# Scores of two heads in 64-row tiles, over two accumulating passes, with a loop hint and a new order table

## The chip, the cores and the metric

One Trainium2 chip, one of its cores. The metric is device time in microseconds (us) from the first to the last instruction of one launch. Engines are written as the profile writes them: PE is TensorE (PEld its weight loads), DVE VectorE, ACT ScalarE, POOL GpSimd, SP SyncE, which here issues every DMA.

## The reference, cut to what matters

```python
x = x + tanh(g_xattn) * attention(layernorm(x), ctx)        # 16 batches, 512 queries, 1601 keys, 16 heads of 16
x = x + tanh(g_ffn) * expert_attention(layernorm(x))        # the same with 512 keys; q, k, v, o weights get
                                                            # a low-rank part chosen per batch by a gate
```

Each attention is `softmax(q k^T) v` per head. The kernel runs it as two stages, "cross" over all 16 batches and then "expert" over all 16.

## The kernel before, in words

**Precision by parts.** A q or k value in f32 is split into three bf16 parts; six products of parts (TERMS) are summed by stacking them as 6 x 16 = 96 contraction rows. Three more rows carry the negated row maximum in three bf16 parts against ones in k. The stacks `qst` and `kst` are filled by DMAs through DRAM (L504 to L508): SP waits for the parts (L479), writes them out (L482), waits until they have landed (`parts_in_dram`), and `fill` reads them back. Heads go in groups of four (G = 4 groups, J = 4 heads j).

**Two uses of a stack.** The *maxima* (`max`, word `x` in the table) use the first 64 rows alone: two heads lie at partitions 0 and 64, and two matmuls of 64 rows (L592) go to two banks; DVE reduces each bank of 128 queries x 512 keys to a maximum (L885). The *scores* (`S`, word `s`) use the whole stack, 99 or 128 rows (KROWS), one head at a time: one matmul to one bank (L648), one exponential of ACT (L757) into `prob`. Four PV matmuls of 32 columns, f32 (`p`, L707), take the four heads of one key tile.

**Order.** There are 13 key tiles in cross (4 in expert), so a batch of cross has 208 `s`, 104 `x`, 52 `p`; expert has 64, 32 and 16. ORDER is a table written out in full: one word per step of TensorE in one loop iteration, and the digits behind a letter name the PSUM bank, out of a pool of seven, that this step fills. TensorE takes the steps strictly in that order, and waits in front of each one until its banks are free (`bank_free`). Each other engine goes through the same table and does its share in that order. Words also stand for projections (`q`, `k`, `v`; `w` is the expert weights), head copies (`h`), transposes (`o`, `a`, `X`), output (`O`), maxima into the stack (`r` on DVE, `M` on PE and ACT) and layernorm statistics (`t` on DVE). The table is software pipelined: `q`, `k`, `v`, the later `x` and the last `M` work for batch b + 1; `X` and `t` for b + 2; the first two `p`, the first `o`, `a` and `O` for b - 1.

**Loops.** `over_batches` runs body(0), a hardware loop over batches 1 to 13 (12 taken back edges), then body(14) and body(15) unrolled, in each stage. Body(14) and body(15) have no `X` and `t`.

**What POOL does, in order, within an iteration of expert:** residual, `pack_v` of group 1, the split of q (L434 to L443), `pack_v` of group 2 (L1056, which waits until the PV steps of group 0 are done), the split of k, a copy, `pack_v` of group 3, the layernorm of batch b + 2 (L1035 to L1043). In cross, k comes in four pieces, and `pack_v` of group 3, which waits for the PV steps of group 1, stands directly ahead of the layernorm whose result `X` transposes (L663).

Of the kernel before, what the change touches and what calls it, by code (L numbers as in the profile page):

```python
# [41 lines left out]
G, J = 4, 4  # L42
# [13 lines left out]
KROWS = [99, 128]  # L56
FILL_DMAS = 6
# [12 lines left out]
        x24 x01 p s3 s5 s6 s2 p x30 x54 s1 s6 h q2 s0 s1 x46 x35 p x62 x10 s3 s4 q5 x62 x13 s4 s0 s5 s6 p x01  # L70
        x25 s3 s6 k4 x30 x26 s1 s5 s4 k3 s0 s6 x14 x52 p p x60 x35 s4 s1 o2 s6 s4 s0 s1 s3 s5 s6 r p p x42 x51
        s3 s0 s6 s4 p x30 x52 s1 s6 s4 s3 p x16 x04 s5 s2 s3 k1 s0 s2 s4 s6 x35 p x30 x42 s5 s6 s1 k3 M1 x20 x45
        x36 p p t s2 s0 s1 s5 s4 s3 s2 s6 p p h x10 x43 x52 s6 s1 k0 x31 s5 s4 s6 a2 s0 x35 x14 p s6 s3 s2 s0 s5
        x16 p x23 x10 s4 s6 s5 s2 p x46 x13 s0 s5 s2 s4 p x16 x50 x23 p s1 a6 s4 s5 s1 s0 s6 k2 r x30 x41 x56 p
        s2 s0 s3 k4 s1 x05 s3 s2 s6 s4 s0 s1 x35 p p x05 x23 s1 s4 s6 s0 p x15 x62 x43 M0 O1 s5 s6 s2 s0 s4 s5
        s3 s6 s1 p p x40 x23 x65 p p s4 s0 x21 x36 s5 X4 s2 s0 s5 o1 s4 s3 s2 s6 v0 s3 s4 x21 h x65 s3 s0 s4 s2
        p x16 x30 x45 p s1 s6 s2 s3 p x41 x20 x65 p p s3 s4 s1 s2 s0 s3 s6 v5 s4 s2 o3 s0 s1 s4 s5 s2 s6 x03 p
        x45 x10 s2 s3 s6 p r p p x21 x30 x46 M5 v2 s0 s3 s1 s4 s5 s0 s6 v3 s1 s0 s2 s5 x64 x13 p p x12 x45 x60 p
        s1 s2 v3 s2 s5 x04 x61 s2 s3 s5 s0 p x46 x52 h s3 s1 s0 s4 p x13 x56 s0 s4 s1 s2 s3 s0 X5 s4 x16 p x23
        x01 s5 s6 s4 s2 p x35 x60 p p x65 x34 s2 s1 s0 v6 s5 s1 s2 s3 s0 x54 p x16 x52 s3 s4 s0 s1 p x36 x50 s4  # L80
        r s2 o1 s3 s4 s6 s2 s5 s0 O3 s4 s2 s1 s5 x06 x34 p p x13 x62 s0 s4 s5 v1 s3 x40 s6 s5 s2 v1 M3 s4 x62
        x15 p p x36
    """,
    False: """
        x12 p p h x45 x60 s3 s2 o1 s4 s3 w5 x62 s3 t s4 w0 s1 s5 s3 s6 s4 s1 q2 x35 x46 s1 s0 s2 p r p x40 x51
        x63 q2 k4 M0 x21 x65 s4 k3 x26 x10 x45 p s2 a3 s1 s6 a2 s0 s4 s3 p h r x65 x01 s2 O4 s3 M2 x60 x51 s3 O4
        s2 s0 x35 x16 p p x25 x41 s3 s0 w6 s3 s5 s0 s2 o4 s3 s1 s5 s6 r p p h x12 x03 x45 v6 s2 v0 s1 x24 x56 s3
        X0 X1 s3 x42 o0 H5 s1 s3 s6 M5 s4 s1 l2 s3 p p p s4 s6 s1 s0 s3 p h x65 x14 s0 s2 w3 g0 s5 s6 s2 c o1 s0
        s4 s5 s6 s3 s2 p r p x14 x63 s5 M0
# [6 lines left out]
class Uses:  # L96


    def __init__(self, plans, members):
        self.loc, self.total = {}, {}  # L100
        for kind, ops in plans.items():
            n, places = 0, {}
            for op in ops:
                if op[0] in members:
                    places[op] = n
                    n += 2 if op[0] == "max" else 1
            self.loc[kind], self.total[kind] = places, n
        self.per_iter = self.total["mid"]
# [39 lines left out]
class Stage:  # L148
# [45 lines left out]
    def order(self):  # L194
# [8 lines left out]
            "s": [(("S", s // self.nk, s % self.nk, j), 0) for s in range(steps) for j in range(J)],  # L203
# [64 lines left out]
def run_stage(nc, st, sems, x_in, x_out, ctxT, w, stacks, tag):  # L268
# [8 lines left out]
    with ctx:  # L277
# [19 lines left out]
        kst = sb("kst", [128, G, J, st.keys], BF16)  # L297
        qst = sb("qst", [128, G, J, T], BF16)
        vs = sb("vs", [128, NK, C])
        vp = [sb(f"vp{i}", [128, NK, VPAD]) for i in range(2)]  # L300
        prob = [sb(f"prob{i}", [128, J, T]) for i in range(NPROB)]
# [146 lines left out]
        def _(sp):  # L448
# [49 lines left out]
            def fill(b, g):  # L498


                if not (isinstance(b, int) and b == 0):
                    sp.wait_ge(tile_full, last_score(b, g) + 1)
                for stack, src in ((qst, qd), (kst, kd)):
                    sp.dma_start(stack[0:96, g, 0:2, :], src[2 * g].rearrange("s d h n -> (s d) h n"))\  # L504
                        .then_inc(fill_done[g], 16)
                    sp.dma_start(stack[64:128, g, 2:4, :], src[2 * g + 1, 0:4].rearrange("s d h n -> (s d) h n"))\
                        .then_inc(fill_done[g], 16)
                    sp.dma_start(stack[0:32, g, 2:4, :], src[2 * g + 1, 4:6].rearrange("s d h n -> (s d) h n"))\  # L508
                        .then_inc(fill_done[g], 16)

            def last_score(b, g):

                if isinstance(b, int):
                    return tiles.at(b - 1, ("S", g, NK - 1, J - 1))

                return tiles.base(b) + (tiles.loc["mid"][("S", g, NK - 1, J - 1)] - tiles.per_iter)
# [6 lines left out]
            for g in range(3):  # L523

                sp.wait_ge(rows_set, 4 * (g + 1))
                fill(0, g)
            sp.wait_ge(rows_set, 4 * G)
# [43 lines left out]
        def _(pe):  # L571
# [7 lines left out]
            def job(where, b, op):  # L579
# [4 lines left out]
                if kind == "max":  # L584
                    _, g, hp, qt, c = op

                    pe.wait_ge(fill_done[g], b * (FILL_DMAS * 16) + FILL_DMAS * 16)
                    several = [qt] if qt is not None else list(range(QT))
                    for i, qt in enumerate(several):
                        for e in range(2):  # L590
                            j, r = 2 * e + hp, 64 * e
                            mm = pe.matmul(psum[banks[e]][:, i * CW[c]:(i + 1) * CW[c]],  # L592
                                           qst[r:r + 64, g, j, 128 * qt:128 * qt + 128],
                                           kst[r:r + 64, g, j, 512 * c:512 * c + CW[c]], start=True, stop=True)
# [42 lines left out]
            def tile_use(where, b, op):  # L637

                bank, kind = psum[st.banks[kind_of(where)][op][0]], op[0]
                bank_free(where, op)  # L640
                if kind == "S":


                    _, g, kt, j = op
                    if kt == 0 and j == 0:
                        pe.wait_ge(tile_done, (tiles.at(where, ("M", g)) if g else tiles.before(where, ("M", 0))) + 1)
                    rows = KROWS[j // 2]
                    mm = pe.matmul(bank[0:KR[kt], :], kst[0:rows, g, j, 128 * kt:128 * kt + KR[kt]],  # L648
                                   qst[0:rows, g, j, :], start=True, stop=True)
                elif kind == "M":  # L650
# [46 lines left out]
            def pv_step(b, s, exps):  # L697
# [8 lines left out]
                for j in range(J):  # L706
                    mm = pe.matmul(heads[32 * j:32 * j + 32, :], vp[g % 2][0:KR[kt], kt, VW * j:VW * j + 32],  # L707
                                   prob[s % NPROB][0:KR[kt], j, :], start=(kt == 0), stop=(kt == NK - 1))
# [16 lines left out]
            def body(b):  # L725
                for op in st.plans[kind_of(b)]:
                    if op[0] != "PV":
                        one(b, st.batch_of(b, op, b), op)
                    else:
                        last = ("S", *divmod(op[1], NK), J - 1)  # L730
                        pv_step(shifted(b, st.turn[op]), op[1], tiles.before(b, last) if st.turn[op] else tiles.at(b, last))

            over_batches(pe, body)
            for op in st.plans["tail"]:
                if op[0] == "PV":
                    pv_step(B - 1, op[1], tiles.at(B - 1, ("S", *divmod(op[1], NK), J - 1)))
# [4 lines left out]
        def _(act):  # L741
# [6 lines left out]
            def tile_use(where, b, op):  # L748
                bank, kind = psum[st.banks[kind_of(where)][op][0]], op[0]
                if kind == "S":  # L750
                    _, g, kt, j = op
                    s = g * NK + kt

                    if j == 0 and not (isinstance(b, int) and b == 0 and s < NPROB):
                        act.wait_ge(pv_done, b * STEPS + s - NPROB + 1)
                    act.wait_ge(tile_full, tiles.at(where, op) + 1)
                    done = act.activation(prob[s % NPROB][0:KR[kt], j, :], bank[0:KR[kt], :], ACT.Exp)  # L757
                    done.then_inc(tile_done, 1)
# [9 lines left out]
                if kind == "M":  # L768
                    g = op[1]
                    seen = bank[:, :].bitcast(BF16).rearrange("p (h q) -> p h q", h=2)  # L770
                    act.activation(qst[32:64, g, 2:4, :], seen[32:64], ACT.Copy)  # L771
                    done = act.activation(qst[96:99, g, 0:2, :], seen[96:99], ACT.Copy)
# [50 lines left out]
        def _(dve):  # L823
# [33 lines left out]
            def job(where, b, op):  # L857
# [17 lines left out]
                if kind == "max":  # L875
                    _, g, hp, qt, c = op
                    for e in range(2):
                        dve.wait_ge(ring_full, n + 1 + e)
                        seen = psum[banks[e]]
                        if qt is not None:  # L880
                            out, seen = mxp[:, QT * hp + qt, 1 - e, c:c + 1], seen[:, 0:CW[c]]
                        else:
                            out = mxp[:, QT * hp:QT * (hp + 1), 1 - e, c]
# [113 lines left out]
        def _(pool):  # L997
# [26 lines left out]
            def fixed_rows(g):  # L1024

                for i, (rows, value) in enumerate(((kst[96:128, g, 0:2, :], 1.0), (qst[32:64, g, 2:4, :], 0.0),
                                                   (kst[32:64, g, 2:4, :], 0.0), (kst[32:35, g, 2:4, :], 1.0))):
                    pool.memset(rows, value).then_inc(rows_set, 1)
                    pool.wait_ge(rows_set, 4 * g + i + 1)
# [176 lines left out]
```

## Time and profile before

| | us |
|---|---|
| median of three runs | 4179.35 (4174.17 to 4179.78) |
| the profiled execution, its own time | 4175.36 |
| its span | 4173.6 |
| start of the last exponential of cross, of the first of expert | 2946.7, 3050.8 |
| PE, DVE, ACT, POOL busy | 3796.1, 3162.7, 2765.1, 1059.4 |

A matmul's end is modelled, and a PE that reads as busy need not be at its peak, so the argument goes by starts of matmuls, by what ends PE's idle time, and by the share of the engines that empty the banks.

### The profile page before, as it was taken

What the parts mean: (1) busy time and instruction counts of PE and PEld (TensorE: products, weight loads), DVE (VectorE), ACT (ScalarE), POOL (GpSimd) and SP (SyncE); (2) the same over time, 40 slices, a digit from 0 to 9 for tenths busy, and PEclk for the clock granted to TensorE, in tenths of its full rate; (3) what the DMA queues carried; (4) which work ended last, traced back from release to release, by engine and by line L of the source; (5) the groups of instructions that cost most, each with busy time, mean ns of one, the idle gap of its engine ahead of it and who ended that gap; (6) DMA issues with size and microseconds to landing.
All of it is one profiled execution on the core that took longest, in us unless ns stands there. A gap on an engine that the chain in (4) does not pass through costs nothing. (4 is left out here: it accounts for less than half of the span.)

```text
span 4173.6 us, 84812 instructions
## 1 busy us (share of the span) xinstructions
PE 3796.1 (91%) x23104; PEld 1495.4 (36%) x23104; DVE 3162.7 (76%) x6141; ACT 2765.1 (66%) x5155; POOL 1059.4 (25%) x1435
## 2 busy tenths in 40 slices
PE   4899999899999999999989999998579999999998
PEld 2233333333333333333333333332234444444443
DVE  5887878777787777878777787886277787878785
ACT  0677676666766667676766767767256766666666
POOL 4312213031121303112131211300234343333330
PEclk7999999999999999999999999999789999999999
DMA  6233324333232433323342332430233333333331
GB/s 178 80 97 77 97 62 125 95 95 94 65 108 59 122 91 95 94 65 109 73 121 81 90 94 65 120 74 1 86 100 116 111 113 113 109 117 106 118 100 60
DMA packets 225801, 393.56 MB, mean 94 GB/s; under 512 B 45698, under 2 KB 123010, under 8 KB 225410
## 3 DMA queue, kind: packets, MB, share of 16 engines
q1 hardware_dynamic: 225410, 388.77, 32.6%
q8 instruction: 194, 3.18, 0.3%
q14 instruction: 197, 1.61, 0.1%
HBM read 217.72 MB, written 170.97 MB: 93 GB/s over the span
## 5 line engine op out<-in xcount | busy, mean ns | idle before, releaser
L885 DVE TENSOR_REDUCE cross_mxp<-cross_bank 128x1 f32<-128x512 f32 (+1 forms) x3328 | 1988.0, 662 | 404.4 <-PE cross_bank L592 390.4
L757 ACT ACTIVATE cross_prob<-cross_bank 128x512 f32<-128x512 f32 (+1 forms) x3328 | 1716.1, 613 | 651.6 <-PE cross_bank L648 647.0
L648 PE MATMUL cross_bank<-cross_qst,cross_kst 99*128 99x512 bf16 (+3 forms) x3328 | 927.6, 393 | 21.6 <-DVE cross_mxp L885 11.0
L707 PE MATMUL cross_heads<-cross_prob,cross_vp 128*32 128x512 f32 x6656 | 856.2, 612 | 0.0
L885 DVE TENSOR_REDUCE expert_mxp<-expert_bank 128x1 f32<-128x512 f32 x1024 | 629.3, 681 | 165.7 <-PE expert_bank L592 160.7
L757 ACT ACTIVATE expert_prob<-expert_bank 128x512 f32<-128x512 f32 x1024 | 543.3, 619 | 269.2 <-PE expert_bank L648 263.8
L592 PE MATMUL cross_bank<-cross_kst,cross_qst 64*128 64x512 bf16 (+1 forms) x4096 | 528.9, 342 | 108.6 <-issue 75.8
L1056 POOL COPY cross_vp<-cross_vs 128x208 f32<-128x208 f32 x256 | 81.9, 365 | 1738.8 <-DVE cross_vs L903 1139.3
L648 PEld LDWEIGHTS cross_bank<-cross_qst,cross_kst 99*128 99x128 bf16 (+3 forms) x3328 | 289.2, 101 | 609.1 <-DVE cross_mxp L885 230.0
L592 PEld LDWEIGHTS cross_bank<-cross_kst,cross_qst 64*128 64x128 bf16 x4096 | 158.0, 94 | 736.2 <-DVE cross_mxp L885 293.2
L648 PE MATMUL expert_bank<-expert_qst,expert_kst 99*128 99x512 bf16 (+1 forms) x1024 | 301.2, 385 | 5.5 <-ACT expert_prob L757 4.1
L707 PEld LDWEIGHTS cross_heads<-cross_prob,cross_vp 128*32 128x32 f32 x6656 | 156.3, 109 | 306.8 <-issue 178.4
L707 PE MATMUL expert_heads<-expert_prob,expert_vp 128*32 128x512 f32 x2048 | 252.1, 604 | 1.6
L592 PE MATMUL expert_bank<-expert_kst,expert_qst 64*128 64x512 bf16 x1024 | 173.4, 408 | 72.7 <-DMA expert_kst<-expert_k 61.2
L621 PE MATMUL cross_bank<-cross_wv,cross_cT 128*128 128x256 f32 (+1 forms) x832 | 207.1, 389 | 13.5 <-DVE cross_vs L903 13.5
L684 PE MATMUL cross_bank<-cross_cT,cross_wk 128*128 128x512 f32 (+1 forms) x512 | 199.9, 520 | 0.0
L621 PEld LDWEIGHTS cross_bank<-cross_wv,cross_cT 128*128 128x128 f32 (+1 forms) x832 | 152.2, 190 | 56.4 <-DVE cross_vs L903 16.4
L903 DVE TENSOR_TENSOR cross_vs<-cross_bank,cross_bv 128x512 f32<-128x512 f32 (+2 forms) x128 | 74.4, 585 | 105.1 <-PE cross_bank L621 103.7
L648 PEld LDWEIGHTS expert_bank<-expert_qst,expert_kst 99*128 99x128 bf16 (+1 forms) x1024 | 89.6, 97 | 159.1 <-ACT expert_prob L757 71.4
L443 POOL TENSOR_TENSOR cross_parts<-cross_rest,cross_parts 128x1024 bf16<-128x1024 f32 (+1 forms) x75 | 134.8, 1798 | 13.5 <-POOL cross_parts L440 13.5
L771 ACT ACTIVATE cross_qst<-cross_bank 32x1024 bf16<-32x1024 bf16 x64 | 65.0, 1015 | 106.3 <-PE cross_bank L654 105.7
L592 PEld LDWEIGHTS expert_bank<-expert_kst,expert_qst 64*128 64x128 bf16 x1024 | 43.3, 94 | 241.3 <-DVE expert_mxp L885 75.3
(168 smaller groups left out, 3208.5 us busy)
## 6 DMA issues: line engine op xcount, KB each, us to landing
cross_k<-cross_parts SPq DMA_DIRECT2D x288, 256.0 KB
cross_kst<-cross_k SPq DMA_DIRECT2D x64, 600.4 KB, 6.6
cross_cT<-in_ctxT SPq DMA_DIRECT2D x16, 1601.0 KB, 13.0
cross_kst<-cross_k SPq DMA_DIRECT2D x64, 400.2 KB, 7.1
cross_q<-cross_parts SPq DMA_DIRECT2D x96, 256.0 KB
expert_q<-expert_parts SPq DMA_DIRECT2D x96, 256.0 KB
expert_k<-expert_parts SPq DMA_DIRECT2D x96, 256.0 KB
cross_kst<-cross_k SPq DMA_DIRECT2D x64, 200.1 KB, 9.1
```

Of the source, the lines that this page charges most:

```text
L443: eng.tensor_tensor(out[:, 2], r, out[:, 1], ALU.subtract).then_inc(split, 1)
L592: mm = pe.matmul(psum[banks[e]][:, i * CW[c]:(i + 1) * CW[c]], qst[r:r + 64, g, j, 128 * qt:128 * qt + 128], kst[r:r + 64, g, j, 512 * c:5 ...
L621: mm = pe.matmul(slot[0:KR[kt], 256 * i:256 * i + 256], cT[:, c, 128 * kt:128 * kt + KR[kt]], wT["v"][:, c, :], start=(c == 0), stop=(c == ...
L648: mm = pe.matmul(bank[0:KR[kt], :], kst[0:rows, g, j, 128 * kt:128 * kt + KR[kt]], qst[0:rows, g, j, :], start=True, stop=True)
L684: mm = pe.matmul(out, wT["k"][:, c, 128 * m:128 * m + 128], cT[:, c, 512 * k:512 * k + CW[k]], start=(c == 0), stop=(c == CC - 1))
L707: mm = pe.matmul(heads[32 * j:32 * j + 32, :], vp[g % 2][0:KR[kt], kt, VW * j:VW * j + 32], prob[s % NPROB][0:KR[kt], j, :], start=(kt == ...
L757: done = act.activation(prob[s % NPROB][0:KR[kt], j, :], bank[0:KR[kt], :], ACT.Exp)
L771: act.activation(qst[32:64, g, 2:4, :], seen[32:64], ACT.Copy)
L885: dve.tensor_reduce(out, seen, AX.X, ALU.max).then_inc(ring_free, 1)
L903: done = dve.tensor_tensor(vs[0:kr, k0:k1, :], slot[0:kr].rearrange("p (b n) -> p b n", n=C)[:, 0:k1 - k0, :], bv[0:kr].unsqueeze(1).broad ...
L1056: last = pool.tensor_copy(vp[g % 2][:, :, VW * j:VW * j + D], vs[:, :, D * (J * g + j):D * (J * g + j + 1)])
```

## The change

Scores go two heads at a time. A stack gets a new index for the half: `stack[64e : 64e+64, g, hp, half, :]`, where half 0 has the first four terms (64 rows) and half 1 the last two and the three rows of the maximum (35 rows). A word `s` now has two banks: four matmuls (two row halves, both heads e), of which the second two add to the first two, and two exponentials. The table has 104 words `s` for cross in place of 208, and 32 in place of 64 for expert. Fills of a group are eight DMAs and not six. The loop is opened with a hint for its back edge. The table of each stage is new.

```diff
-KROWS = [99, 128]
-FILL_DMAS = 6
+FIRST = 4
+HALF_ROWS = [64, 35]
+FILL_DMAS = 8
...
-            with engine.Fori(1, B - 2) as b:
+            with nc.Fori(1, B - 2, engines=[engine.engine], hint_back_edge=True) as b:
...
-                    sp.dma_start(stack[0:96, g, 0:2, :], src[2 * g].rearrange("s d h n -> (s d) h n"))\
-                    sp.dma_start(stack[64:128, g, 2:4, :], src[2 * g + 1, 0:4].rearrange("s d h n -> (s d) h n"))\
-                    sp.dma_start(stack[0:32, g, 2:4, :], src[2 * g + 1, 4:6].rearrange("s d h n -> (s d) h n"))\
+                    for e in range(2):
+                        sp.dma_start(stack[64 * e:64 * e + 64, g, :, 0, :],
+                                     src[2 * g + e, 0:FIRST].rearrange("s d h n -> (s d) h n"))\
+                        sp.dma_start(stack[64 * e:64 * e + 32, g, :, 1, :],
+                                     src[2 * g + e, FIRST:].rearrange("s d h n -> (s d) h n"))\
...
-                    mm = pe.matmul(bank[0:KR[kt], :], kst[0:rows, g, j, 128 * kt:128 * kt + KR[kt]],
-                                   qst[0:rows, g, j, :], start=True, stop=True)
+                    for half in range(2):
+                        for e in range(2):
+                            r = slice(64 * e, 64 * e + HALF_ROWS[half])
+                            mm = pe.matmul(psum[banks[e]][0:KR[kt], :], kst[r, g, hp, half, 128 * kt:128 * kt + KR[kt]],
+                                           qst[r, g, hp, half, :], start=(half == 0), stop=(half == 1))
+                            if half == 1:
+                                mm.then_inc(tile_full, 1)
...
+                    for e in range(2):
+                        act.wait_ge(tile_full, tiles.at(where, op) + 1 + e)
+                        act.activation(prob[s % NPROB][0:KR[kt], hp, e, :], psum[banks[e]][0:KR[kt], :], ACT.Exp)\
+                            .then_inc(tile_done, 1)
```

Of the tables, two stretches, before and after: in cross from the 26th PV step of the batch (the first `p`) to `X`; in expert from the fourth PV step of the batch (the first `p`) to the first `x` of batch b + 1 (the last word):

```
cross before   p s4 s0 x21 x36 s5 X4
cross after    p x04 s21 x63 v5 x21 x40 s63 v5 x34 h s21 x60 p p s54 x61 x23 v0 X1
expert before  p h r x65 x01 s2 O4 s3 M2 x60 x51 s3 O4 s2 s0 x35 x16 p p x25 x41 s3 s0 w6 s3 s5 s0 s2 o4
               s3 s1 s5 s6 r p p h x12
expert after   p x02 x61 h M3 O4 s25 x06 x31 p p x62 s05 x43 o1 O6 s20 s43 x51 p p r x31
```

POOL's memsets of constant rows, ahead of the loops, become two of `kst` per group in place of four.

## Rows read from the trace of the kernel before

**Rows 1.** The page, busy time by engine.
```profile
PE 3796.1 (91%) x23104; PEld 1495.4 (36%) x23104; DVE 3162.7 (76%) x6141; ACT 2765.1 (66%) x5155; POOL 1059.4 (25%) x1435
```

**Rows 2.** Windows: stretch, its length, busy us and count by engine, PEclk, DMA.
```profile
1182.00:1362.00 180.00, 168.48 (x1048) 62.85 (x1050) 139.08 (x254) 123.25 (x233) 38.34 (x47) 0.96 0.34 91
...
1181.00:1199.00 18.00, 11.51 (x65) 2.72 (x56) 8.37 (x16) 6.12 (x12) 4.04 (x8) 0.81 0.85 248
...
1199.00:1217.00 18.00, 18.00 (x104) 6.12 (x104) 16.37 (x30) 11.78 (x23) 11.37 (x8) 1.00 0.34 109
...
1271.00:1289.00 18.00, 13.62 (x81) 5.82 (x80) 8.54 (x16) 10.49 (x21) 4.96 (x11) 0.82 0.73 153
...
1325.00:1343.00 18.00, 17.93 (x120) 6.12 (x119) 16.75 (x29) 13.60 (x27) 0.00 (x0) 1.00 0.01 1
...
3189.00:3259.00 70.00, 65.48 (x396) 29.93 (x396) 55.54 (x127) 48.79 (x90) 27.12 (x43) 0.98 0.34 113
```

**Rows 3.** Timeline around a back edge of cross: start, length, work, idle before.
```profile
1000.80 0.39 PE L592 MATMUL cross_bank<-cross_kst,cross_qst 64*128 64x512 bf16 x2
...
1007.66 1.03 PE L592 MATMUL cross_bank<-cross_kst,cross_qst 64*128 64x512 bf16 x4 [6.46 <-issue]
...
1008.29 2.48 DVE L885 TENSOR_REDUCE cross_mxp<-cross_bank 128x1 f32<-128x512 f32 x4 [5.78 <-PE cross_bank L592]
```

**Rows 4.** Timeline: the output projections of batches 11 to 13 as marks.
```profile
2436.24 1.89 PE L611 MATMUL cross_bank<-cross_wo,cross_attnT 128*128 128x256 f32 x8
...
2536.47 1.95 PE L611 MATMUL cross_bank<-cross_wo,cross_attnT 128*128 128x256 f32 x8
...
2616.57 1.89 PE L611 MATMUL cross_bank<-cross_wo,cross_attnT 128*128 128x256 f32 x8
...
2707.93 1.95 PE L611 MATMUL cross_bank<-cross_wo,cross_attnT 128*128 128x256 f32 x8
...
2780.29 1.89 PE L611 MATMUL cross_bank<-cross_wo,cross_attnT 128*128 128x256 f32 x8
```

**Rows 5.** Timeline of POOL and PE around X.
```profile
1097.61 1.28 POOL L1056 COPY cross_vp<-cross_vs 128x208 f32<-128x208 f32 x4 [9.76 <-PE cross_heads L707]
...
1100.97 2.17 POOL L1043 TENSOR_SCALAR cross_xt<-cross_xt,cross_nmean,cross_rstd 128x256 f32<-128x256 f32 x4 [0.22 <-POOL cross_rstd L1039]
...
1103.19 1.11 PE L663 MATMUL cross_bank<-cross_ident,cross_xt 128*128 128x128 f32 x4 [4.39 <-POOL cross_xt L1043]
```

**Rows 6.** Timeline of PE, POOL and SP in one expert iteration.
```profile
3144.09 1.06 PE L707 MATMUL expert_heads<-expert_prob,expert_vp 128*32 128x512 f32 x8
...
3145.36 0.76 POOL L1056 COPY expert_vp<-expert_vs 128x64 f32<-128x64 f32 x4 [2.51 <-PE expert_heads L707]
...
3147.20 6.42 SPq L482 DMA_DIRECT2D expert_k<-expert_parts  x6
...
3158.08 1.92 PE L707 MATMUL expert_heads<-expert_prob,expert_vp 128*32 128x512 f32 x16
...
3160.95 0.58 SPq L508 DMA_DIRECT2D expert_kst<-expert_k  x1
...
3164.07 1.46 PE L592 MATMUL expert_bank<-expert_kst,expert_qst 64*128 64x512 bf16 x6 [4.07 <-DMA expert_kst<-expert_k]
```

**Rows 7.** Timeline of PE, expert, three runs of matmuls back to back.
```profile
3153.96 0.61 PE L592 MATMUL expert_bank<-expert_kst,expert_qst 64*128 64x512 bf16 x4
...
3154.50 0.61 PE L648 MATMUL expert_bank<-expert_qst,expert_kst 128*128 128x512 bf16 x2
...
3154.95 1.03 PE L633 MATMUL expert_bank<-expert_uc,expert_vw 128*128 128x256 f32 x4
```

**Rows 8.** Groups of instructions by line and form: busy us, mean ns; idle before.
```profile
L885 DVE TENSOR_REDUCE cross_mxp<-cross_bank 128x1 f32<-128x512 f32 x3072 | 1903.3, 682 | 376.9 <-PE cross_bank L592 362.8
...
L757 ACT ACTIVATE cross_prob<-cross_bank 128x512 f32<-128x512 f32 x3072 | 1588.4, 614 | 569.5 <-PE cross_bank L648 566.2
...
L757 ACT ACTIVATE expert_prob<-expert_bank 128x512 f32<-128x512 f32 x1024 | 543.3, 619 | 269.2 <-PE expert_bank L648 263.8
```

More of the change, by code:

```diff
@@ L75 @@
[L75 to L79, printed above, removed]
@@ L202, in order @@
         todo = {
-            "s": [(("S", s // self.nk, s % self.nk, j), 0) for s in range(steps) for j in range(J)],
+            "s": [(("S", s // self.nk, s % self.nk, j), 0) for s in range(steps) for j in range(2)],
             "p": [(("PV", s), -1) for s in range(late, steps)] + [(("PV", s), 0) for s in range(late)],
@@ L296, in run_stage @@
         parts = [sb(f"parts{i}", [128, 3, CC, 512], BF16) for i in range(2)]
-        kst = sb("kst", [128, G, J, st.keys], BF16)
-        qst = sb("qst", [128, G, J, T], BF16)
+        kst = sb("kst", [128, G, 2, 2, st.keys], BF16)
+        qst = sb("qst", [128, G, 2, 2, T], BF16)
         vs = sb("vs", [128, NK, C])
         vp = [sb(f"vp{i}", [128, NK, VPAD]) for i in range(2)]
-        prob = [sb(f"prob{i}", [128, J, T]) for i in range(NPROB)]
+        prob = [sb(f"prob{i}", [128, 2, 2, T]) for i in range(NPROB)]
         hsb = sb("hsb", [128, T])
@@ L590, in job @@
                         for e in range(2):
-                            j, r = 2 * e + hp, 64 * e
+                            r = 64 * e
                             mm = pe.matmul(psum[banks[e]][:, i * CW[c]:(i + 1) * CW[c]],
-                                           qst[r:r + 64, g, j, 128 * qt:128 * qt + 128],
-                                           kst[r:r + 64, g, j, 512 * c:512 * c + CW[c]], start=True, stop=True)
+                                           qst[r:r + 64, g, hp, 0, 128 * qt:128 * qt + 128],
+                                           kst[r:r + 64, g, hp, 0, 512 * c:512 * c + CW[c]], start=True, stop=True)
                             if qt == several[-1]:
@@ L637, in tile_use @@
             def tile_use(where, b, op):
-                bank, kind = psum[st.banks[kind_of(where)][op][0]], op[0]
+                banks, kind = st.banks[kind_of(where)][op], op[0]
+                bank = psum[banks[0]]
                 bank_free(where, op)
                 if kind == "S":
-                    _, g, kt, j = op
-                    if kt == 0 and j == 0:
+                    _, g, kt, hp = op
+                    if kt == 0 and hp == 0:
                         pe.wait_ge(tile_done, (tiles.at(where, ("M", g)) if g else tiles.before(where, ("M", 0))) + 1)
-                    rows = KROWS[j // 2]
-                    mm = pe.matmul(bank[0:KR[kt], :], kst[0:rows, g, j, 128 * kt:128 * kt + KR[kt]],
-                                   qst[0:rows, g, j, :], start=True, stop=True)
-                elif kind == "M":
+                    for half in range(2):
[5 more added lines that the diff above has]
+                                mm.then_inc(tile_full, 1)
+                    return
+                if kind == "M":
                     pe.wait_ge(m_step, b * (5 * G) + 5 * (op[1] + 1))
@@ L729, in body @@
                     else:
-                        last = ("S", *divmod(op[1], NK), J - 1)
-                        pv_step(shifted(b, st.turn[op]), op[1], tiles.before(b, last) if st.turn[op] else tiles.at(b, last))
+                        last = ("S", *divmod(op[1], NK), 1)
+                        done = tiles.before(b, last) if st.turn[op] else tiles.at(b, last)
+                        pv_step(shifted(b, st.turn[op]), op[1], done + 1)
             over_batches(pe, body)
@@ L735, in _ @@
                 if op[0] == "PV":
-                    pv_step(B - 1, op[1], tiles.at(B - 1, ("S", *divmod(op[1], NK), J - 1)))
+                    pv_step(B - 1, op[1], tiles.at(B - 1, ("S", *divmod(op[1], NK), 1)) + 1)
                 else:
@@ L748, in tile_use @@
             def tile_use(where, b, op):
-                bank, kind = psum[st.banks[kind_of(where)][op][0]], op[0]
+                banks, kind = st.banks[kind_of(where)][op], op[0]
+                bank = psum[banks[0]]
                 if kind == "S":
-                    _, g, kt, j = op
+                    _, g, kt, hp = op
                     s = g * NK + kt
-                    if j == 0 and not (isinstance(b, int) and b == 0 and s < NPROB):
+                    if hp == 0 and not (isinstance(b, int) and b == 0 and s < NPROB):
                         act.wait_ge(pv_done, b * STEPS + s - NPROB + 1)
-                    act.wait_ge(tile_full, tiles.at(where, op) + 1)
-                    done = act.activation(prob[s % NPROB][0:KR[kt], j, :], bank[0:KR[kt], :], ACT.Exp)
-                    done.then_inc(tile_done, 1)
+                    for e in range(2):
+                        act.wait_ge(tile_full, tiles.at(where, op) + 1 + e)
+                        act.activation(prob[s % NPROB][0:KR[kt], hp, e, :], psum[banks[e]][0:KR[kt], :], ACT.Exp)\
+                            .then_inc(tile_done, 1)
                     return
@@ L1024, in fixed_rows @@
             def fixed_rows(g):
[L1026 to L1029, printed above, removed]
+                for e in range(2):
+                    pool.memset(kst[64 * e + 32:64 * e + 64, g, :, 1, :], 1.0).then_inc(rows_set, 1)
+                    pool.wait_ge(rows_set, 2 * g + e + 1)
             def layernorm(b):
```

54 lines of the change are left out of this document (28 added, 26 removed).

## The prediction, made before the changed kernel ran

> **What bounds the kernel now.** I read the page first: PE is busy for 91% of the span and DVE for 76% [rows 1], which says only that these two are the candidates, since a pipelined matmul reads as busy beyond its streaming. Next the windows. An iteration of cross takes about 181 us, with 139 us of DVE work and 123 us of ACT in 180 us [rows 2]. Cut into stretches of 18 us it is not even: in two of the good stretches DVE works 16.37 and 16.75 us of 18, over 90%, while in two of them it works 8.37 and 8.54, with the clock at a mean of 0.81 and 0.82 [rows 2]. So the loop is bound by DVE and PE together, and twice per iteration both stand still. The timeline names the two places.
>
> First, the back edge. PE starts a matmul at 1000.80 and the next at 1007.66, after 6.46 us of "issue", that is, waiting for nothing that the profile shows; DVE then idles 5.78 us until PE gives it a bank [rows 3]. PE's next matmuls run partly at 1.2 GHz (18 us at a mean of 0.81 is 3.4 us of clock lost). Second, `X`. It stands five words behind the PV step for which POOL has to wait before its pack and layernorm; POOL begins the pack at 1097.61, finishes the layernorm at 1103.14, and PE waits 4.39 us for it [rows 5], then again runs at 1.2 GHz for a while.
>
> The trace holds the price of both, with all knock-on effects, because batch 14 is unrolled and has no `X`. The output projection is a mark that each iteration passes twice. Across a taken back edge the marks are 2536.47 - 2436.24 = 100.23 apart; across the exit of the loop 2707.93 - 2616.57 = 91.36: 8.87 us less. Around `X` they are 2616.57 - 2536.47 = 80.10 apart; in batch 14, 2780.29 - 2707.93 = 72.36: 7.74 us less [rows 4]. An iteration with neither stall would thus take about 165 us.
>
> Expert differs. In its 70 us iteration PE is busy 65.48 and one stall explains nearly all the rest, 4.07 us for a DMA; there is no room for a stop at its back edge [rows 2, 6]. The chain behind the 4.07 us is: fourth PV step of the batch ends at 3145.15, POOL packs v and only then splits k, SP writes the parts, waits for them, issues the fill, and the first `x` of the next batch starts at 3164.07 [rows 6]. That is 18.9 us from PV step to `x`, against 14.9 us that PE takes for the words between (its last PV before the stall ends at 3158.08 + 1.92 = 3160.0).
>
> **The hint.** 12 taken back edges in cross. The mark difference of 8.87 also holds the statistics (`t`) that batch 14 lacks, some of it DVE work; I take 8.0. Sum: 12 x 8.0 = -96. Bounds: 0, if the hint fetches nothing in time; 12 x (6.46 + 3.4) = -119 if the stop and its clock loss were all on the path. In expert 0. What was late behind the stop is DVE, which then has its next `x` at once. The stop scales with the size of the body, as the trace has it: 1048 matmuls and 1050 loads in cross, 396 and 396 in expert [rows 2].
>
> The Trainium skill (Runtime: NRT & Kernel Launch, Instruction fetch mechanics) says that TensorE's instruction memory holds 2048 instructions, and that a taken branch whose target is not in the window waits for a fetch. The trace agrees: 2098 matmuls and loads in cross and 6.46 us, 792 in expert and no stop. By that rule the new cross body, 416 instructions longer, still needs the fetch, so what the hint does decides the whole term.
>
> **X later.** In the new table 18 words lie between that PV step and `X`, in place of 5. By widths of [rows 7] (0.22 us for an `x` or half an `s`, two such for an `s`, four for a `v`) they stream for about 8 us; POOL needs 1103.14 - 1097.61 = 5.5 us plus the wait on statistics, which now stand directly ahead of that PV step: four reads and four merges on DVE behind at most two queued `x`, about 4.5 us, then 4.2 us of layernorm, 8.7 in all. At the pace of this stretch (165 us for some 132 us of streaming, x1.25) PE arrives after 10 us. So the stall goes. From 7.74 I take off 0.9 for the eight transposes themselves, which stay (no more than the 1.03 of four f32 matmuls twice as wide [rows 7]): 6.8 x 14 iterations = -95. Bounds: 0 to -108. If the cover is gone by the 1.3 us that it has to spare, each further us costs 14.
>
> **Scores in 64-row tiles.** Before, two scores are two matmuls of 512 columns: 3154.50 to 3154.95 is 0.45 for two. After, they are two concurrent pairs: four matmuls of 64 rows at 3153.96 are followed after 0.54 [rows 7]. Two pairs are 0.44 if each streams as one matmul, which leaves 0.10 for the change of tiling; in the other sequence of [rows 7], where tiling stays, there is no such remainder. So streaming is even. The bound upwards, pairs that do not overlap, would be +0.44 for each of 1664 + 512 = 2176 pairs, +957; the 0.54 for four matmuls excludes it, though these don't accumulate into a bank that was just written. Below nothing there is no reason for a gain. I take +0.01 for cross, +17.
>
> Changes of tiling: `s` now shares the tiling of `x`, but `s` and `p` alternate more finely. Counted around the table they are 128 before and 130 after in cross, 40 and 51 in expert. Cross: 2 x 16 x 0.10 = +3. The merge that the change of tiling could pay for has been spent on interleaving.
>
> **Expert.** POOL's chain still starts at the fourth PV step. Behind it the fill has two more issues of up to 0.58 us on SP (+0.9). PE's cover shrinks: 7 `x` in place of 8 and one `r` in place of 2, so by DVE's 0.68 per bank [rows 8] about 12.6 us in place of 14.9. The rest of the loop, from that `x` round to the PV step, took 51 us and gets the work that left: one `x` (1.36), one `r` (about 1.0), one `w` (0.67), 3.0 on DVE; for PE 11 changes of tiling (1.1). The iteration is the chain plus this rest: +0.9 + 3.0 = +3.9 at worst. DVE has 55.54 us in the iteration [rows 2], so some 41 of the 51 us of the rest; in that slack I let half of 3.0 vanish: +2.4 x 15 = +36. Bounds: 0 (all absorbed) to +75, with the clock lost in a longer stall (0.98 now [rows 2]) at the upper end.
>
> **At nothing:** Q and K in expert stand 2 us earlier, but POOL waits for the PV step; ACT's exponentials keep their number and size (614 and 619 ns each [rows 8]); the memsets run ahead of the loops under SP's first loads; in cross the fill of the next batch has 24 us of streaming between the last `k` and the first `x` of b + 1 in place of 33, x1.25 = 30, for a chain of about 25 us (split 2, twelve writes of about 1.07 [rows 6] of which six remain, landing 3, fill 4, landing 9). Its cover is 5 us; were it gone, each us costs 15.
>
> Sum: 4175.4 - 96 - 95 + 17 + 3 + 36 = 4040, against the profiled execution's own time; the median of the runs stands 4.0 above that, so I say 4042. A measurement of this kernel tells 0.2%, 8 us, from no change.
>
> **Rivals.**
> *The finer table packs DVE tighter* (faster still). With both stalls gone DVE has 141 us of work in 165; its best stretch has 93% [rows 2], which would be 152. If half of that comes, 7 us in 16 batches, -112: 3930. For it: `s` and `x` now alternate nearly one to one. Against: the stretches shown as good are at 91% already, and the mean of 85% comes from stretches rich in projections, which stay.
> *Pairs of banks* (slower). A word `s` now waits until two of the seven banks are free, and its second bank stays held while ACT does the first, 0.61 us [rows 8]. With an `x` in DVE's hands, one filled, an `s` in ACT's hands and one to fill, eight banks are wanted. TensorE takes words in order, so an `s` that waits for ACT keeps the next `x` from DVE. Each 0.1 us per pair is 218 us: 4260. It decides from 146 / 2176 = 0.067 us per pair. Against it: ACT is busy for 123 us of 180, so it rarely has two exponentials waiting. The Trainium skill (TensorEngine Tiling, Gotcha 1: PSUM Pressure) warns that row tiles write to different banks and so raise the pressure on PSUM; by it, this is the way the change would lose.
> *The hint does nothing:* 4042 + 96 = 4138.
> *Late chains:* expert's 3.9 in full and up to 3 us per iteration for the fill in cross, 22 + 45: 4110.
>
> **How the numbers follow.** The forecast as reckoned, 0.48; tighter packing 0.17; hint without effect 0.10; late chains 0.12; pairs of banks 0.09; several small losses that leave no difference 0.04. Faster is 0.48 + 0.17 + 0.10 + 0.12 = 0.87, same 0.04, slower 0.09. The likeliest case by itself spans 4000 to 4085; 3940 to 4145 takes in the late chains, the idle hint and over half of the tighter packing, 0.8 in all.
>
> **What would show it.** Cross: no idle of PE over 2 us to "issue" at L592 and none to POOL at L663, a mean clock near 0.99 in the loop, an iteration near 165 us with DVE at 85%. Expert: the wait on the DMA of `kst` near 6 us in place of 4.07, an iteration of 72 to 73 us. Pairs: starts 0.44 to 0.45 apart from one score pair to the next. I am wrong if PE's idle goes over to ACT as releaser of score banks (pairs of banks), if DVE passes 90% (packing), or if 6 us of issue remain.

## The result, and the profile after

| | median us | range | against before |
|---|---|---|---|
| before | 4177.41 | 4174.17 to 4179.78 | |
| changed | 4135.35 | 4132.38 to 4137.59 | 0.9899, 95% interval 0.9883 to 0.9914 |

The change made the kernel 42 us faster, 1% and clear of the spread of the runs. The forecast was 137 us faster, at 4042, and 4135 is just inside the outer range and far outside the range of the likeliest case. The profiled execution has a span of 4133.9 us. From the first matmul of expert to the end the traces show 1196 us before and 1279 after: cross gave 123 us, and expert took 84 of them back. The page after:

```profile
PE 3785.2 (92%) x27456; PEld 1433.7 (35%) x27456; DVE 3183.6 (77%) x6141; ACT 2796.2 (68%) x5155; POOL 1036.9 (25%) x1419
```

Windows of one iteration of cross (171 us in place of 181) and of one of expert (75 in place of 70), columns as in [rows 2]:

```profile
1170.00:1341.00 171.00, 166.94 (x1266) 59.82 (x1268) 139.44 (x256) 125.94 (x235) 38.34 (x47) 0.99 0.37 96
...
3125.00:3200.00 75.00, 66.74 (x456) 29.15 (x454) 57.27 (x128) 48.84 (x88) 26.84 (x41) 0.93 0.33 104
```

In cross DVE has the same 139 us of work and the mean clock is 0.99. For expert the one iteration of [rows 2], at 0.98, was a good one. Over twelve iterations of expert's loop the mean clock fell from 0.96, in the kernel before, to 0.93:

```profile
3189.00:4032.00 843.00, 791.69 (x4706) 363.38 (x4706) 666.71 (x1524) 582.40 (x1058) 322.12 (x493) 0.96 0.34 111
...
3074.00:3976.00 902.00, 804.92 (x5479) 351.58 (x5478) 693.63 (x1526) 586.59 (x1057) 322.61 (x493) 0.93 0.33 104
```

The marks of [rows 4], the output projections of batches 11 to 13, now on L610:

```profile
2310.41 1.99 PE L610 MATMUL cross_bank<-cross_wo,cross_attnT 128*128 128x256 f32 x8
...
2416.37 1.95 PE L610 MATMUL cross_bank<-cross_wo,cross_attnT 128*128 128x256 f32 x8
...
2480.72 1.99 PE L610 MATMUL cross_bank<-cross_wo,cross_attnT 128*128 128x256 f32 x8
...
2582.59 1.95 PE L610 MATMUL cross_bank<-cross_wo,cross_attnT 128*128 128x256 f32 x8
...
2646.98 1.99 PE L610 MATMUL cross_bank<-cross_wo,cross_attnT 128*128 128x256 f32 x8
```

Around `X` they are 64.35 us apart in batch 13 (2480.72 - 2416.37), and 64.39 in batch 14, which has no `X`: it costs nothing now, where it cost 7.74. Across a taken back edge they are 105.96 apart, across the exit 101.87: 4.1 us are left of 8.87.

The back edge, to be set beside [rows 3]. TensorE's timeline and DVE's:

```profile
961.18 0.59 PE L650 MATMUL cross_bank<-cross_qst,cross_kst 64*65 64x512 bf16 x4
...
965.51 2.92 PE L678 MATMUL cross_bank<-cross_xT,cross_wq 128*128 128x512 f32 x3 [3.73 <-issue]
...
969.39 2.48 DVE L894 TENSOR_REDUCE cross_mxp<-cross_bank 128x1 f32<-128x512 f32 x4 [5.75 <-PE cross_bank L591]
```

PE's last matmuls before it start at 961.18, and 3.73 us of issue follow them, in place of 6.46. DVE still idles 5.75.

`X`, to be set beside [rows 5]:

```profile
1056.58 1.28 POOL L1064 COPY cross_vp<-cross_vs 128x208 f32<-128x208 f32 x4 [5.72 <-PE cross_heads L713]
...
1059.95 2.17 POOL L1051 TENSOR_SCALAR cross_xt<-cross_xt,cross_nmean,cross_rstd 128x256 f32<-128x256 f32 x4 [0.22 <-POOL cross_rstd L1047]
...
1067.74 1.04 PE L668 MATMUL cross_bank<-cross_ident,cross_xt 128*128 128x128 f32 x8
```

POOL is done at 1062.12 and PE comes for the result at 1067.74, with no idle time ahead of it. That is 5.6 us to spare, where I had reckoned 1.3.

Expert, to be set beside [rows 6]:

```profile
3177.95 1.07 PE L713 MATMUL expert_heads<-expert_prob,expert_vp 128*32 128x512 f32 x8
...
3179.22 0.76 POOL L1064 COPY expert_vp<-expert_vs 128x64 f32<-128x64 f32 x4 [8.16 <-PE expert_heads L713]
...
3181.05 6.48 SPq L480 DMA_DIRECT2D expert_k<-expert_parts  x6
...
3189.13 1.92 PE L713 MATMUL expert_heads<-expert_prob,expert_vp 128*32 128x512 f32 x16
...
3196.89 0.57 SPq L506 DMA_DIRECT2D expert_kst<-expert_k  x1
...
3199.32 0.61 PE L591 MATMUL expert_bank<-expert_kst,expert_qst 64*128 64x512 bf16 x2 [8.26 <-DMA expert_kst<-expert_k]
```

The fourth PV step ends at 3179.02, the first `x` of the next batch starts at 3199.32: 20.3 us of chain, in place of 18.9. PE is out of other work at 3191.05, 12.0 us after the PV step in place of 14.9, and waits 8.26.

### The profile page after: what moved, and what is told of

It is laid out like the page before. It is cut to its first block and busy times, and to the rows that moved or that the text cites. A ratio compares the mean times of both kernels' runs of the same rounds, so it can differ in the third digit from the quotient of the medians.

```text
span 4133.9 us, 93569 instructions
## 1 busy us (share of the span) xinstructions
PE 3785.2 (92%) x27456; PEld 1433.7 (35%) x27456; DVE 3183.6 (77%) x6141; ACT 2796.2 (68%) x5155; POOL 1036.9 (25%) x1419
## 5 line engine op out<-in xcount | busy, mean ns | idle before, releaser
L650 PE MATMUL cross_bank<-cross_qst,cross_kst 64*128 64x512 bf16 (+1 forms) x6656 | 918.4, 379 | 7.8 <-ACT cross_prob L766 3.9
L591 PE MATMUL cross_bank<-cross_kst,cross_qst 64*128 64x512 bf16 (+1 forms) x4096 | 598.4, 338 | 44.1 <-DVE cross_mxp L894 16.3
L650 PEld LDWEIGHTS cross_bank<-cross_qst,cross_kst 64*128 64x128 bf16 (+1 forms) x6656 | 288.7, 96 | 517.0 <-DVE cross_mxp L894 170.4
L591 PE MATMUL expert_bank<-expert_kst,expert_qst 64*128 64x512 bf16 x1024 | 198.5, 404 | 136.9 <-DMA expert_kst<-expert_k 125.4
L650 PE MATMUL expert_bank<-expert_qst,expert_kst 64*128 64x512 bf16 (+1 forms) x2048 | 296.4, 391 | 8.5 <-ACT expert_prob L766 4.8
L713 PEld LDWEIGHTS cross_heads<-cross_prob,cross_vp 128*32 128x32 f32 x6656 | 141.2, 108 | 328.3 <-issue 178.4
L432 POOL CAST cross_parts<-cross_kf 128x1024 bf16<-128x1024 f32 (+1 forms) x60 | 51.2, 853 | 568.9 <-ACT cross_kf L796 568.9
L796 ACT ACTIVATE cross_kf<-cross_bank,cross_bk 128x512 f32<-128x512 f32 (+1 forms) x128 | 74.3, 593 | 105.4 <-PE cross_bank L689 100.8
L650 PEld LDWEIGHTS expert_bank<-expert_qst,expert_kst 64*128 64x128 bf16 (+1 forms) x2048 | 89.1, 96 | 141.7 <-ACT expert_prob L766 38.5
```

What stands on the lines that cost most here:

```text
L432: eng.tensor_copy(out[:, 0], src).then_inc(split, 1)
L650: mm = pe.matmul(psum[banks[e]][0:KR[kt], :], kst[r, g, hp, half, 128 * kt:128 * kt + KR[kt]], qst[r, g, hp, half, :], start=(half == 0), ...
L796: done = act.activation(kf[c % 2][:, m, 0:CW[c]], src, ACT.Identity, bias=bk[:, m:m + 1])
```

## Experiments

Each ran beside the kernel before on one chip; times are medians. "Old" is the kernel before, "changed" the kernel after. The branch's own duration comes from TensorE's branch records in the traces, and so does the length of an iteration, the mean of the twelve distances between them: 180.9 us in cross and 70.2 in expert in the old kernel.

### The hint taken away again

```diff
-            with nc.Fori(1, B - 2, engines=[engine.engine], hint_back_edge=True) as b:
+            with engine.Fori(1, B - 2) as b:
```

> The changed kernel with its loops opened without the hint; nothing else differs. Theory 1 (the hint takes away only part of TensorE's stop): in cross, the stop at L591/L678 behind the back edge goes from about 3.9 us back to 6 to 6.5 us and the mark distance across a taken edge from 106.4 to about 109 to 110 us; DVE's and ACT's stops, which lie under it, return too; the time rises by 12 x 3 to 12 x 4.5 = 36 to 54 us to about 4180. Theory 2 (the smaller stop is due to the new table or the longer body, the hint does nothing): stop and time stay as in the changed kernel, 4135, within 8 us. Expert should not change under either.

4142.80 us, ratio 0.9917 (0.9901 to 0.9934). The iteration of cross is 172.9 us in place of 170.9. TensorE's timeline at a back edge:

```profile
1315.23 0.59 PE L650 MATMUL cross_bank<-cross_qst,cross_kst 64*65 64x512 bf16 x4
...
1321.28 2.92 PE L678 MATMUL cross_bank<-cross_xT,cross_wq 128*128 128x512 f32 x3 [5.46 <-issue]
```

The stop is 5.46 us; the branch takes 6.5 us here, 4.8 in the changed kernel. Theory 1 holds in kind, yet its price was set too high: the hint is worth some 2 us an iteration, 25 in the twelve, and 7 us in all by the medians. Behind the two loops the profiled execution of the changed kernel is slower than this one, by 11 us in cross and 7 in expert. In expert a part of it is a stop on PE that this run has not:

```profile
3982.46 0.50 PE L591 MATMUL expert_bank<-expert_kst,expert_qst 64*128 64x512 bf16 x2 [3.47 <-issue]
```

It stands 7 us behind the last branch of expert; what causes it, and the rest of the difference, stays open. In the changed kernel the hint all but fails.

### The same hint in the old kernel

```diff
-            with engine.Fori(1, B - 2) as b:
+            with nc.Fori(1, B - 2, engines=[engine.engine], hint_back_edge=True) as b:
```

> The kernel before with the hint alone (old tables, old scores). My prediction took the hint at -96 us on this kernel. Theory 1 (the gain depends on where in its block the branch falls, unknown here): somewhere between 0 and -106 us, the stop behind a taken edge between 0 and 6.46 us, and the gain is 12 times the shrinkage of the mark distance 100.23. Theory 2 (the hint always leaves some 4 us): -12 x 4.4 = -53 us, 4125.

4087.91 us, ratio 0.9788 (0.9771 to 0.9804): -90 us. The same edit, one of whose effects I had forecast at -96, does nearly all of it here. TensorE's timeline behind the edge shows no stop:

```profile
1321.52 0.39 PE L592 MATMUL cross_bank<-cross_kst,cross_qst 64*128 64x512 bf16 x2
...
1322.28 0.62 PE L592 MATMUL cross_bank<-cross_kst,cross_qst 64*128 64x512 bf16 x4 [0.37 <-DVE cross_mxp L885]
```

The branch takes 0.35 us in place of 6.3. So the step "the hint takes the stop away" is true of one code and not of the other. What differs is length, order and place of the loop's code, and the next four runs move nothing but the place.

### Where the branch lies

```diff
+            slot = {engine.engine: 223} if cross and engine.engine == mybir.EngineType.PE else None
-            with nc.Fori(1, B - 2, engines=[engine.engine], hint_back_edge=True) as b:
+            with nc.Fori(1, B - 2, engines=[engine.engine], hint_back_edge=True, head_slot=slot) as b:
```

`head_slot` sets at which instruction of a block of 256 the loop's first instruction lies. TensorE's cross body has 3049 instructions in the trace, so the branch lies 232 further round the block: 223 puts it at 199, 33 at 9, 84 at 60, 134 at 110. The Trainium skill (Runtime: NRT & Kernel Launch, Instruction fetch mechanics) gives 256 instructions as the size of a fetched block. No run here shows that size by itself.

> The changed kernel, hint kept, TensorE's cross loop shifted in memory so that its branch is the tenth instruction of a fetch block of 256. Theory 1 (with the hint the fetch of the loop's head begins only when TensorE enters the block that holds the branch, so the distance between block start and branch is the time it has): the stop is nearly whole, 5.5 to 6.5 us in place of 3.9, +20 to +35 us. Theory 2 (the remaining 3.9 us come from the size of a body of 3049 instructions or from waiting for the blocks after the first): no change, 4135 within 8 us.

> As the run before, but the branch is the 200th instruction of its block. Theory 1: at TensorE's 3049 instructions in 170 us, 200 instructions are about 11 us of lead against a fetch of some 6.5 us, so the stop disappears (under 0.5 us), the stretch at 1.2 GHz behind it too, and the mark distance across a taken edge falls from 106.4 to that of the loop's exit, 101.9; the time falls by 12 x 4.5 = 54 us to about 4081. Theory 2: 4135 within 8 us, stop 3.9 us.

> Branch at the 60th instruction of its block. With the branch at the 10th the branch instruction took about 4.8 us, at the 200th 0.35. If the lead is what counts and TensorE goes through 3049 instructions in 166 us (18 per us), 50 instructions more are 2.8 us more: the branch instruction takes about 2.0 us (theory 1). If only the half of the block counts, or the first block is always late, it stays at 4.8 or is 0.35 (theory 2).

> Branch at the 110th instruction of its block, 5.5 us more than at the 10th. Theory 1: the branch instruction takes 0.35 to 0.5 us, the iteration of cross 166 us, the whole time near 4070. Theory 2: still several us.

| branch at | branch takes, taken edges, us | iteration of cross, us | time, us |
|---|---|---|---|
| 9 | 4.4 to 5.6 | 171.0 | 4132.42, ratio 0.9885 |
| 60 | 4.5 to 5.5 | 171.5 | 4133.61, one run |
| 110 | 0.4 to 1.6 | 165.3 | 4056.68, one run |
| 199 | 0.3 to 0.4 | 166.2 | 4070.51, ratio 0.9747 (0.9731 to 0.9763) |
| the changed kernel, place not known | 4.3 to 5.0 | 170.9 | 4135.35 |

TensorE's timeline at an edge, branch at 9, then at 60:

```profile
1145.48 3.67 PE L679 MATMUL cross_bank<-cross_xT,cross_wq 128*128 128x512 f32 x4 [3.99 <-issue]
```

```profile
1139.42 3.29 PE L679 MATMUL cross_bank<-cross_xT,cross_wq 128*128 128x512 f32 x4 [4.64 <-issue]
```

Branch at 110, and at 199:

```profile
1111.45 0.59 PE L651 MATMUL cross_bank<-cross_qst,cross_kst 64*65 64x512 bf16 x4
...
1112.25 1.98 PE L679 MATMUL cross_bank<-cross_xT,cross_wq 128*128 128x512 f32 x4 [0.21 <-DVE cross_mxp L895]
```

```profile
1112.70 0.60 PE L651 MATMUL cross_bank<-cross_qst,cross_kst 64*65 64x512 bf16 x4
...
1113.23 1.98 PE L679 MATMUL cross_bank<-cross_xT,cross_wq 128*128 128x512 f32 x4
```

At 199 the projection follows its predecessors without idle time, and a whole iteration, with the columns of [rows 2], runs at the full clock:

```profile
1112.00:1278.00 166.00, 165.00 (x1261) 59.07 (x1260) 138.85 (x255) 125.82 (x234) 38.35 (x47) 1.00 0.38 99
```

So nothing but the place of the code costs the changed kernel 65 us, two thirds of what the prediction gave the hint. The rival, a body too long to be helped, falls: with the same 3049 instructions the stop is gone. My own picture of the mechanism falls in part too. It wanted a longer stop at 9, of 5.5 to 6.5 us, then 2.0 at 60 and nothing at 110; the branch took 4.8 us at 9 in the mean, 5.2 at 60, and about what I expected at 199 alone. What the runs show is that the stop goes somewhere between 60 and 110, by one execution each; why there was not found. The head of the loop and all code behind it moved along with the branch, so these runs do not tell whether the place of the branch counts or that of the head. Nor is the branch all: at 110 it takes longer than at 199, and the iteration is 0.9 us shorter.

### The order on GpSimd in expert

```diff
                     if prep:
                         split_parts(pool, pool_past, b + 1, -1, tile_here)
-                    pack_v(b, 2, None)
-                    if prep:
                         split_parts(pool, pool_past, b + 1, 0, tile_here)
+                    pack_v(b, 2, None)
```

> The changed kernel, but in expert GpSimd splits k before it packs the values of group 2 (two calls exchanged), so that the split no longer waits for the fourth PV step. Theory 1 (the chain PV step, pack, split, write, fill is what grew and costs expert 75.2 us an iteration): the split of k starts right behind that of q, about 7 us earlier; the wait on the fill at L591 falls from 8.3 us to under 1.5, the mean clock of an iteration from 0.93 up to 0.98 or more, the iteration to 65 to 68 us; the time falls by 15 x 7 to 15 x 10 = 105 to 150 us to 3985 to 4030. Theory 2 (the eight smaller DMAs of the fill or the alternation of tilings are what expert pays for): the iteration falls by 2 us or less, -30 us at most.

3981.35 us, ratio 0.9524 (0.9508 to 0.9540): 154 us less than the changed kernel. GpSimd's timeline:

```profile
3201.25 1.04 POOL L432 CAST expert_parts<-expert_kf 128x1024 bf16<-128x1024 f32 x1 [0.42 <-POOL expert_parts L441]
...
3208.98 0.76 POOL L1064 COPY expert_vp<-expert_vs 128x64 f32<-128x64 f32 x4 [0.85 <-PE expert_heads L713]
```

The split of k (L432) starts at once behind that of q, and the pack, which waits for the PV step, comes behind it and waits 0.85. Of the wait on the fill, 125.4 us in 16 on PE in the changed kernel, only short waits of the weight loads are left, here with their total, times and longest, and then the window of one iteration:

```profile
PEld expert_bank L591 <- DMA expert_kst<-expert_k: 12.4, 13, 2.3
...
3180.00:3245.00 65.00, 64.35 (x455) 27.77 (x453) 58.45 (x128) 48.59 (x89) 26.71 (x42) 1.00 0.37 121
```

65.2 us in place of 75.1, at a clock of 1.00. The stall accounts for 8.3; the other 1.6 go along with the clock, which had a mean of 0.93. Theory 1 holds, slightly over its upper bound.

> The kernel before with the same exchange. Theory 1: its wait of 4.07 us goes with the clock lost behind it, the iteration falls from 70.4 to 64 to 66 us, -60 to -95 us, to 4085 to 4120. Theory 2 (the wait is cover for something else that is late next, for instance DVE): iteration 69 us or more, -20 us or less.

The same edit in the old kernel: 4119.01 us, ratio 0.9859 (0.9842 to 0.9875), -60, an iteration of 66.2 in place of 70.2. By its waits (total us, times, longest) more of the wait of the weight loads stays than in the new table (63.4 us in 13 before the edit):

```profile
PEld expert_bank L592 <- DMA expert_kst<-expert_k: 26.1, 13, 2.4
```

Its k stands later than in the new table, which may be why; that wasn't tried. The new table of expert is thus not bad in itself: with the chain cut it is the faster of the two, 65.2 against 66.2.

### X moved in the old table

```diff
-        x65 p p s4 s0 x21 x36 s5 X4 s2 s0 s5 o1 s4 s3 s2 s6 v0 s3 s4 x21 h x65 s3 s0 s4 s2
+        x65 p p s4 s0 x21 x36 s5 s2 s0 s5 o1 s4 s3 s2 s6 v0 s3 s4 x21 h x65 s3 s0 X1 s4 s2
```

> The kernel before with one word of the cross table moved: the first X goes 13 words later, so that some 7 us of TensorE work and not 1 lie between the PV step and it. It prices the stall at X by itself. Theory 1 (X is placed too early): no wait at L663 over 0.5 us, mark distance around X from 80.10 to about 73 us, -6.8 x 14 = -95 us or up to -108, to 4072 to 4085. Theory 2 (the time given back is lost again to waits for banks): -40 us or less.

The word stands 16 words later, not 13 as I had counted, and fills bank 1 in place of 4. 4084.97 us, ratio 0.9774 (0.9757 to 0.9790): -94 us, from one word. The iteration is 174.2 us. Of the waits at `X` (before: 81.1 us in 16) two are left, both ahead of the loop:

```profile
PE cross_bank L663 <- POOL cross_xt L1043: 19.5, 2, 11.7
```

### The new tables with the old scores

```diff
-        ... s51 ...     (a pair of scores in banks 5 and 1)
+        ... s5 s1 ...   (in the old kernel, with the hint)
```

> The new tables and the hint with the old scores: each word of a score pair becomes two words of one score each, in the same two banks, in full-array tiling; fills of six DMAs. It tells the tiling from the table. Theory 1 (the tables made the difference in cross and expert, and the pair tiling pays only for changes of tiling that this fine table would otherwise have): expert is slow here too, 74 to 76 us an iteration, with a wait on the fill of 6 us or more; cross is slower than in the changed kernel by the added changes of tiling, some 2 x 55 x 0.10 = 5 to 11 us an iteration, so 4190 to 4320 in all. Theory 2 (the pairs of banks are what costs): cross 2 to 5 us an iteration faster than the changed kernel, expert under 73 us, 4030 to 4100 in all.

4157.82 us, ratio 0.9952 (0.9935 to 0.9969). Here the branch happens to fall well (0.35 us), so cross compares with the run whose branch lies at 199: 171.5 us an iteration against 166.2. No idle time of PE is left in it, 170.88 us of 171, while DVE works 82%:

```profile
1149.00:1320.00 171.00, 170.88 (x1052) 57.19 (x1052) 139.53 (x255) 125.73 (x234) 38.91 (x48) 1.00 0.35 95
```

Pairs are worth 5.4 us an iteration with this table. By count of words it has 215 changes of tiling in place of 130, so 0.063 us for each that pairs save; the 0.10 of [rows 7] is the gap at one change. That the changes of tiling are the whole of the 5.4 us is an inference from these counts. The Trainium skill (TensorEngine Tiling, Key Properties) says that changing the tiling mode drains TensorE. The run agrees as far as it goes, more changes and 5.4 us more. Expert takes 75.1 us an iteration, as in the changed kernel, and waits for the same fill:

```profile
PE expert_bank L589 <- DMA expert_kst<-expert_k: 101.7, 15, 8.3
```

So expert's loss sits in the order of the words and not in pairs or in the eight DMAs of a fill. My expected 4190 to 4320 was too high, since it did not foresee the free back edge. Pairs of banks as a cost, theory 2, is out: nothing got faster without them.

### Both losses mended, in either kernel

Edits as above: the changed kernel with `head_slot` 223 and the new order on GpSimd; the old kernel with the hint, the moved `X` and that order.

> The changed kernel with the branch at the 200th instruction of its block and the exchanged calls on GpSimd in expert. If the two losses that the runs so far name are separate, one in each stage, they add: 4135 - 64 - 154 = 3917. If they overlap, above 3940.

> The kernel before, old tables and full-array scores, with the hint, the moved X and the exchanged calls: 4178 - 90 - 94 - 60 = 3934 if all add. Against best_new it says what pairs and new tables are worth once neither kernel stalls: by the iterations (165.0 against 166.1 us in cross, 66.1 against 65.2 in expert) nothing, within 15 us.

| | median us | ratio to before | cross, expert iteration |
|---|---|---|---|
| new scores and tables | 3920.38 | 0.9384 (0.9367 to 0.9401) | 166.2, 65.2 |
| old scores and tables | 3947.44 | 0.9449 (0.9433 to 0.9465) | 166.7, 66.2 |

The two losses of the changed kernel add as they should, 3920 against 3917. What the title of the change names, pairs of scores with a table to go with them, is worth 27 us once neither kernel stalls; the hint and the place of `X` by themselves are worth 90 and 94 in the old kernel. The page of the faster one, DVE at 81%:

```profile
PE 3730.8 (95%) x27456; PEld 1407.5 (36%) x27456; DVE 3195.0 (81%) x6141; ACT 2797.1 (71%) x5155; POOL 1039.9 (27%) x1419
```

## Why the prediction was wrong, step by step

**What bounds the kernel.** Right. Both stalls in cross were where the windows and the timeline put them, and the price of each, read from the marks of unrolled batches, was borne out by an edit to that one alone: 8.0 an edge gave -96, measured -90; 6.8 for `X` gave -95, measured -94.

**"The hint", -96.** This is the step that failed in cross. In the changed kernel it is worth 7 us. The price came from a stop of the old code, and the rival at 0, "if the hint fetches nothing in time", had a chance of 0.10. Nothing in the trace of before could tell where the branch of the new body would lie, and the same hint leaves 0.3 to 5.6 us per branch, depending on that place. For a cost that depends on the layout of code that does not exist yet, 0.10 was too little.

**"X later", -95.** Right in mechanism: the wait is gone in the loop, with 5.6 us to spare. Its size was measured in the old kernel alone, -94; in the changed one it can't be told from the rest of the table.

**Streaming and changes of tiling in cross, +17 and +3.** Somewhat too dear. Without the hint the changed kernel needs 172.9 us an iteration, the old one with `X` moved 174.2: -1.2 x 16 = -19. With the stop at the back edge gone from both it is 166.2 against 166.7, -8. The sentence that the gain of the shared tiling had been spent on interleaving fits: 128 and 130 changes of tiling, and 215 with 5.4 us more when the new table runs with the old scores.

**"Expert", +36.** This is the other step that failed, as a term that was too small: +84. The named chain was the right one, and each of its parts was found: chain 20.3 (18.9 + 0.9 = 19.8 forecast), cover 12.0 (12.6). Two things were wrong. I let half of the 3.0 us that moved into the rest of the loop vanish in its slack; the rest grew by 3.5, from 51.3 to 54.8. And I put the clock only into the upper bound: with a stop twice as long the mean clock went from 0.96 to 0.93. How much of the 3.5 is work that moved and how much is clock, the rows don't separate. The iteration grew by 4.9 us in place of 2.4, 58 in the twelve distances; 25 more lie in the batches outside them. A part of the 25 belongs to this one execution or to where its code lies: in the six other traces with this order of the stage it takes 1269 to 1274 us and not 1279. The rest of the 25 stays open.

The terms as measured, -7 for the hint, -94 for `X`, -19 for the rest of cross and +84 for expert, give -36; the change gave -42. The sum of the forecast had a slip too: 4040 and the 4.0 to the median make 4044, not 4042.

**Rivals.** "The hint does nothing", 4138, came nearest, and that is in part luck: the hint gave 89 us less than forecast, and expert's 48 too many were nearly offset by the 39 that the rest of cross came out below its terms. Of "late chains" the half in expert came true, more than in full (4.9 us an iteration against 3.9), and the half in cross did not: PE waits once for `kst` there, 10.3 us, as before (7.8). "Pairs of banks" did not occur: PE's idle time in cross that ends with ACT at `s` and `x` is 16.4 us in 20 waits, against 11.5 in 18 before. Nor did the tighter packing: with the branch well placed DVE works 139 us of 166, 84%, as the forecast had it.

## What to carry to other kernels

Price a stall from a stretch of the same program that lacks it: unrolled first and last iterations of a loop are such stretches, and here their marks, after the deductions, gave two prices (8.0 and 6.8 us) within 7% of what the edits that removed them gave (7.5 and 6.7). When work moves out of the cover of a latency chain, add the whole of it to the period unless a row shows that the other part absorbs work, and add the clock that a longer stop costs. If an engine stops at a loop's back edge in spite of a hint, move the loop head by a hundred instructions or so and measure: a branch hint worth 90 us in one layout was worth 7 in another.

## What the runs showed of the hardware that I had not expected

With the hint, the duration of the same taken branch on TensorE depends on where the loop's code is placed, and not evenly: 4.4 to 5.6 us with the branch at 9, 4.5 to 5.5 at 60, 0.4 to 1.6 at 110, 0.3 to 0.4 at 199. The 13th branch of cross, which is not taken, took 0.08 to 0.09 us in each of these runs, as it did without a hint.

Two row tiles that accumulate over two passes stream as evenly as pairs that don't. In expert of the run at 199, one word `s` (four matmuls) and then two (eight):

```profile
3912.35 0.60 PE L651 MATMUL expert_bank<-expert_qst,expert_kst 64*128 64x512 bf16 x4
...
3912.88 0.66 PE L602 MATMUL expert_bank<-expert_ident,expert_hsb 128*128 128x128 f32 x4
...
3916.54 1.03 PE L651 MATMUL expert_bank<-expert_qst,expert_kst 64*128 64x512 bf16 x8
...
3917.50 0.66 PE L602 MATMUL expert_bank<-expert_ident,expert_hsb 128*128 128x128 f32 x4
```

The first takes 0.53 us to the start of what follows and the second 0.96, so one more word, two scores in two passes, takes 0.43 us. Two full-array scores took 0.45 [rows 7], and the prediction had said 0.44 to 0.45.
